# Hopfield preparation: a three-batch turn on VectorE, sums of squares by tokens, inverse roots transposed by TensorE

### Which function is being tuned?

```python
x = layernorm(hidden)                    # outer norm, kept as h for the residual
x = layernorm(h) * ln_w + ln_b
q = (x @ Wq + bq).reshape(B, S, 16, 8)   # B = 8 batches, S = 512 tokens
k = (x @ Wk + bk).reshape(B, S, 16, 8)
v = (x @ Wv + bv).reshape(B, S, 16, 8)
q = q / max(norm(q, axis=-1), 1e-12)     # one norm for each token and head of 8 features
k = k / max(norm(k, axis=-1), 1e-12)
```

### Which lines change?

VectorE's turn now works on three batches: it norms batch b+1, and between the steps of that norm it multiplies and subtracts for batch b-1 (units, rests) and takes values and sums of batch b. TensorE makes the sums of squares with tokens on the partitions, 16 columns for each tile of 128 tokens, so that the sums of q and k together are 128 x 128 numbers; the exponential spreads each over the 8 features of its head, and TensorE turns the result back into the feature layout, where VectorE reads it from PSUM. ScalarE's copies of batch b-1 go between its steps for batch b. The stores of each of the three parts count on a semaphore of their own, so that a part waits only for its own stores. The later stages are the same.

```diff
+    if squared:
+        squared()
 ...
-        inv = [sc.sb(f"{n}_inv", [P, S]) for n in "qk"]
+        inv, spread_inv = sc.sb("inv", [P, 2 * NT, NH]), sc.sb("spread_inv", [P, 2 * NT, NH, HD])
 ...
-        ss_ps = [sc.ps(f"{n}_ss", [P, S]) for n in "qk"]
+        ss_ps = sc.ps("ss", [P, 2 * NT, NH])
+        inv_ps = [sc.ps(f"{n}_inv_ps", [P, NT, P]) for n in "qk"]
 ...
                 def values(b):
-                    for n, name in enumerate("qk"):
-
-                        dve.wait_ge(PE.sem, PE.at(b, f"{name}_ss"))
-                        dve.tensor_scalar(inv[n][:, :], ss_ps[n][:, :], 1e-24, None, ALU.max).then_inc(*DV(f"{name}_ss"))
                     dve.wait_ge(PE.sem, PE.at(b, "v"))
                     dve.tensor_tensor(v[:, bass.ds(b * NT, NT), :], v_ps[:, :, :],
                                       PACK_A.of(wt, "bv").unsqueeze(1).to_broadcast([P, NT, D]), ALU.add)\
                        .then_inc(*DV("v"))
 
+                def sums(b):
+                    dve.wait_ge(PE.sem, PE.at(b, "ss"))
+                    dve.wait_ge(AC.sem, AC.at(b - 1, "inv"))
+                    dve.tensor_scalar(inv[:, :, :], ss_ps[:, :, :], 1e-24, None, ALU.max).then_inc(*DV("ss"))
+
                 def units(b):
                     for n, name in enumerate("qk"):
-                        dve.wait_ge(AC.sem, AC.at(b, f"{name}_inv"))
-                        dve.tensor_tensor(unit[n][:, :], inv[n][:, :], qk[n][:, :], ALU.mult)\
-                           .then_inc(*DV(f"{name}_unit"))
-
-                def project(b, more):
-
-                    if more:
-                        norm_h(b + 1)
-                        norm_x(b + 1, lambda: values(b))
-                    else:
-                        values(b)
-                    units(b)
+                        dve.wait_ge(PI.sem, PI.at(b, f"{name}_inv"))
+                        dve.tensor_tensor(unit[n][:, :], inv_ps[n][:, :, :].rearrange("p t c -> p (t c)"), qk[n][:, :],
+                                          ALU.mult).then_inc(*DU(f"{name}_unit"))
+
+                def rests(b):
                     for n, name in enumerate("qk"):
-                        dve.wait_ge(AC.sem, AC.at(b, f"{name}_p0"))
+                        dve.wait_ge(A0.sem, A0.at(b, f"{name}_p0"))
                         dve.wait_ge(PR.sem, PR.at(b - 1, f"{name}_rest2"))
                         dve.tensor_tensor(rest[n][:, :], unit[n][:, :], part[n][0][:, :], ALU.subtract)\
-                           .then_inc(*DV(f"{name}_rest"))
-                    dve.wait_ge(DV.sem, DV.at(b, "k_rest"))
+                           .then_inc(*DU(f"{name}_rest"))
 
                 dve.wait_ge(first_in, 16)
                 norm_h(0)
                 norm_x(0)
                 dve.wait_ge(loaded, 16)
                 dve.wait_ge(rest_in, 17)
-                with nc.vector.Fori(0, B - 1) as b:
-                    project(b, True)
-                project(B - 1, False)
+                norm_h(1)
+                norm_x(1, lambda: values(0), lambda: sums(0))
+                with nc.vector.Fori(1, B - 1) as b:
+                    norm_h(b + 1, lambda: units(b - 1), lambda: rests(b - 1))
+                    norm_x(b + 1, lambda: values(b), lambda: sums(b))
+                units(B - 2)
+                rests(B - 2)
+                values(B - 1)
+                sums(B - 1)
+                units(B - 1)
+                rests(B - 1)
+                dve.wait_ge(DU.sem, DU.at(B - 1, "k_rest"))
 ...
-                norms(0)
-                with nc.gpsimd.Fori(0, B - 1) as b:
-                    norms(b + 1)
-                    thirds(b)
+                for b in range(2):
+                    root(b, "h")
+                    root(b, "x")
+                with nc.gpsimd.Fori(1, B - 1) as b:
+                    root(b + 1, "h")
+                    thirds(b - 1)
+                    root(b + 1, "x")
+                thirds(B - 2)
                 thirds(B - 1)
 ...
+                def turn_in(b):
                     pe.wait_ge(DN.sem, DN.at(b, "x_out"))
                     pe.wait_ge(AC.sem, AC.at(b - 1, "xt"))
                     for t in range(NT):
                         mm = pe.transpose(xt_ps[:, t, :], xn[:, t, :], ident)
                     mm.then_inc(*PE("xt"))
+
+                def turn_inverse(b):
+
+                    pe.wait_ge(AC.sem, AC.at(b, "inv"))
+                    for n, name in enumerate("qk"):
+                        pe.wait_ge(DU.sem, DU.at(b - 1, f"{name}_unit"))
+                        for t in range(NT):
+                            mm = pe.transpose(inv_ps[n][:, t, :], spread_inv[:, n * NT + t, :, :].rearrange("p h d -> p (h d)"), ident)
+                        mm.then_inc(*PI(f"{name}_inv"))
+
+                def products(b):
                     pe.wait_ge(AC.sem, AC.at(b, "xt"))
                     for n, name in enumerate("qk"):
                         pe.wait_ge(AC.sem, AC.at(b - 1, f"{name}_sq"))
 ...
                         mm = pe.matmul(v_ps[:, t, :], xt[:, t * P:(t + 1) * P], PACK_A.of(wt, "wv"),
                                        start=True, stop=True)
                     mm.then_inc(*PE("v"))
+                    pe.wait_ge(DV.sem, DV.at(b - 1, "ss"))
                     for n, name in enumerate("qk"):
                         pe.wait_ge(AC.sem, AC.at(b, f"{name}_sq"))
-                        pe.wait_ge(DV.sem, DV.at(b - 1, f"{name}_ss"))
-                        pe.matmul(ss_ps[n][:, :], headsum, qk2[n][:, :], start=True, stop=True)\
-                          .then_inc(*PE(f"{name}_ss"))
+                        for t in range(NT):
+                            mm = pe.matmul(ss_ps[:, n * NT + t, :], qk2[n][:, t * P:(t + 1) * P],
+                                           headsum.rearrange("p (h d) -> p h d", d=HD)[:, :, 0], start=True, stop=True)
+                    mm.then_inc(*PE("ss"))
+
+                turn_in(0)
+                products(0)
+                with nc.tensor.Fori(1, B) as b:
+                    turn_in(b)
+                    turn_inverse(b - 1)
+                    products(b)
+                turn_inverse(B - 1)
 ...
-                def batch(b, more):
+                def turned_in(b):
                     act.wait_ge(PE.sem, PE.at(b, "xt"))
                     act.wait_ge(PE.sem, PE.at(b - 1, "v"))
                     act.activation(xt[:, :], xt_ps[:, :, :].rearrange("p t c -> p (t c)"), ACT.Identity,
                                    bias=PACK_A.of(wt, "ln_b"), scale=PACK_A.of(wt, "ln_w")).then_inc(*AC("xt"))
+
+                def raw_and_square(b, n):
+                    name = "qk"[n]
+                    bias = PACK_A.of(wt, f"b{name}")
+                    act.wait_ge(PE.sem, PE.at(b, name))
+                    act.wait_ge(DU.sem, DU.at(b - 1, f"{name}_unit"))
+                    act.activation(qk[n][:, :], qk_ps[n][:, :], ACT.Identity, bias=bias).then_inc(*AC(name))
+                    act.wait_ge(PE.sem, PE.at(b - 1, "ss"))
+                    act.activation(qk2[n][:, :], qk_ps[n][:, :], ACT.Square, bias=bias).then_inc(*AC(f"{name}_sq"))
+
+                def inverse(b):
+                    act.wait_ge(DV.sem, DV.at(b, "ss"))
+                    act.activation(inv[:, :, :], inv[:, :, :], ACT.Ln).then_inc(*AC("log"))
+                    act.wait_ge(AC.sem, AC.at(b, "log"))
+                    act.wait_ge(PI.sem, PI.at(b - 1, "k_inv"))
+                    act.activation(spread_inv[:, :, :, :], inv[:, :, :].unsqueeze(3).to_broadcast([P, 2 * NT, NH, HD]),
+                                   ACT.Exp, scale=-0.5).then_inc(*AC("inv"))
+
+                def first_part(b, n):
+                    name = "qk"[n]
+                    act.wait_ge(DU.sem, DU.at(b, f"{name}_unit"))
+                    act.wait_ge(stored[0], b * 16 * stores_of(0) + 1)
+                    act.activation(part[n][0][:, :], unit[n][:, :], ACT.Copy).then_inc(*A0(f"{name}_p0"))
+
+                def second_part(b, n):
+                    name = "qk"[n]
+                    act.wait_ge(DU.sem, DU.at(b, f"{name}_rest"))
+                    act.wait_ge(stored[1], b * 16 * stores_of(1) + 1)
+                    act.activation(part[n][1][:, :], rest[n][:, :], ACT.Copy).then_inc(*A1(f"{name}_p1"))
+
+                def batch(b, late, more):
+                    turned_in(b)
                     if more:
                         square_h(b + 1)
-                    for n, name in enumerate("qk"):
-                        bias = PACK_A.of(wt, f"b{name}")
-                        act.wait_ge(PE.sem, PE.at(b, name))
-                        act.wait_ge(DV.sem, DV.at(b - 1, f"{name}_unit"))
-                        act.activation(qk[n][:, :], qk_ps[n][:, :], ACT.Identity, bias=bias).then_inc(*AC(name))
-                        act.wait_ge(PE.sem, PE.at(b - 1, f"{name}_ss"))
-                        act.activation(qk2[n][:, :], qk_ps[n][:, :], ACT.Square, bias=bias).then_inc(*AC(f"{name}_sq"))
```

(100 more changed lines are left out.)

### Where does the old version spend its time?

One profiled execution on the slowest core, in us unless ns is written; L12 is line 12 of the kernel. 1 busy time (PEld: TensorE's weight loads), 2 busy tenths in 40 slices (PEclk: granted clock), 3 DMA queues, 4 the chain that ended last, 5 costly groups with the idle time before them and its releaser, 6 DMA issues. The chain is left out here.

```text
span 2885.7 us, 44190 instructions
## 1 busy us (share of the span) xinstructions
PE 1978.1 (69%) x10732; PEld 674.0 (23%) x10732; DVE 2045.7 (71%) x4222; ACT 1281.0 (44%) x1571; POOL 911.7 (32%) x1072
## 2 busy tenths in 40 slices
PE   4479999998667888861316766666676588887622
PEld 2112222211232222241201111111132222222321
DVE  6637777778576787757266888989935677776671
ACT  5778999995433454500014333333123335554000
POOL 2210000000132333310227888888811313332102
PEclk7789999999777999955657777777688789998555
DMA  4332111111142111120300000000001411110203
GB/s 150 90 92 62 57 53 56 56 38 32 48 113 56 46 47 42 36 91 0 106 0 0 1 0 0 0 0 0 0 0 44 130 40 46 46 47 30 87 0 106
DMA packets 131987, 133.56 MB, mean 46 GB/s; under 512 B 18240, under 2 KB 120768, under 8 KB 131648
## 3 DMA queue, kind: packets, MB, share of 16 engines
q1 hardware_dynamic: 130624, 129.95, 15.4%
q0 software_dynamic: 1280, 2.62, 0.3%
HBM read 68.80 MB, written 57.02 MB: 44 GB/s over the span
## 5 line engine op out<-in xcount | busy, mean ns | idle before, releaser
L606 ACT ACTIVATE h_pr<-h_s 128x1024 f32<-128x1024 f32 x512 | 498.0, 1022 | 97.5 <-PE h_s L645 86.2
L945 ACT ACTIVATE layer_attn_pr<-layer_attn_s 128x1024 f32<-128x1024 f32 (+2 forms) x384 | 327.7, 882 | 335.1 <-PE layer_attn_s L995 334.8
L699 DVE TENSOR_REDUCE h_top<-h_m 128x1 f32<-128x512 f32 x512 | 333.7, 681 | 104.7 <-PE h_m L622 103.8
L2317 POOL TENSOR_TENSOR all_v<-ss_st,ss_c_sb 128x512 f32<-128x512 f32 x256 | 328.7, 1296 | 75.3 <-DVE ss_st L2254 71.5
L930 POOL TENSOR_SCALAR_AFFINE_SELECT layer_attn_pr<-layer_attn_pr 128x256 f32<-128x256 f32 (+1 forms) x384 | 185.5, 483 | 497.2 <-ACT layer_attn_pr L945 497.0
L967 PE MATMUL layer_attn_m<-layer_attn_ks,layer_attn_qs 64*128 64x128 bf16 (+3 forms) x1024 | 278.4, 315 | 50.0 <-DVE layer_attn_top L1075 37.6
L1075 DVE CUSTOM_DVE_ANT_0 layer_attn_masked_m<-layer_attn_m,layer_attn_ramp 128x384 bf16<-128x384 f32 (+1 forms) x512 | 303.2, 614 | 13.2 <-PE layer_attn_m L967 6.1
L2254 DVE TENSOR_TENSOR_SCAN ss_st<-ss_decay,ss_u 128x512 f32<-128x512 f32 x256 | 310.0, 1211 | 0.0
L658 PE MATMUL h_o<-h_pr,h_vq 128*32 128x512 f32 x2048 | 274.5, 608 | 0.5 <-ACT h_pr L606 0.5
L645 PE MATMUL h_s<-h_qs,h_ks 64*128 64x512 bf16 x1024 | 222.9, 386 | 6.9 <-ACT h_pr L606 5.6
L1071 DVE TENSOR_REDUCE layer_attn_top<-layer_attn_m 128x2 f32<-128x256 f32 (+1 forms) x256 | 142.9, 560 | 104.0 <-PE layer_attn_m L971 98.9
(11 more groups left out here) (349 smaller groups left out, 3185.1 us busy)
## 6 DMA issues: line engine op xcount, KB each, us to landing
layer_attn_qs<-stack_q SPq DMA_DIRECT2D x128, 98.0 KB
h_ks<-stack_k SPq DMA_DIRECT2D x128, 96.0 KB
stack_q<-heads_layer_q_part SPq DMA_DIRECT2D x96, 128.0 KB, 2.3
stack_k<-heads_layer_k_part SPq DMA_DIRECT2D x96, 128.0 KB, 2.3
layer_attn_ks<-stack_k SPq DMA_DIRECT2D x128, 96.0 KB
expert_planes<-layer_experts_in_zeros SPq DMA_DIRECT2D x16, 512.0 KB, 2.9
h_qs<-stack_q SPq DMA_DIRECT2D x64, 98.0 KB
stack_q<-heads_h_q_part SPq DMA_DIRECT2D x48, 128.0 KB, 2.3
```

The costliest lines, as they stand in the source:

```text
L606: act.activation(pr[2 * (p % 2) + p2][:, :, :], s_ps[p2][:, :, :], ACT.Exp, scale=1.0)\
L699: dve.tensor_reduce(top[g % 2][:, j % 2, j // 2, qt:qt + 1], m_ps[(g + n) % 2][:, :], AX.X, ALU.max, negate=True).then_inc(m_read, 1)
L945: act.activation(pr_of(g, u)[:, :, 0:w], s_ps[u % 2][:, :, 0:w], ACT.Exp, scale=SCALE)\
L2317: pool.tensor_tensor(hc[j % HC], st[j % STATES][:, :], c_sb[f][:, :], ALU.mult)\
```

### How fast was the old version?

| what | value |
|---|---|
| time, median of 3 (range) | 2891.19 us (2886.99 to 2901.08) |
| the profiled execution: its own time | 2887.43 us |
| its span | 2885.7 us |
| busy VectorE / TensorE / ScalarE / GpSimd over the span | 71% / 69% / 44% / 32% |
| first operation of the attention after the stage (start) | 151.48 us |

### What was predicted before the run?

The prediction took a chain from engine to engine to bound the Hopfield preparation, with no engine full. Seven turns saving 26 us, less an end longer by about 2, net 24: 2867 us, range 2855 to 2880.

### What happened to the run time?

Run time went down by 0.64%.

| | before | after |
|---|---|---|
| time, median (range), 5 runs each | 2891.19 us (2886.99 to 2901.08) | 2875.57 us (2871.23 to 2879.40) |
| ratio after / before, 95% interval | | 0.9936 [0.9917, 0.9956] |
| the profiled execution: its own time | 2887.43 us | 2871.23 us |
| its span | 2885.7 us | 2869.3 us |
| first operation of the attention (end of the stage) | 151.48 us | 130.35 us |

The kernel is faster by a little: the ratio of 0.9936 is 18.5 us of 2891, and the medians lie 15.6 us apart. In the profiled executions the spans differ by 16.4 us, and the stage is 21.1 us shorter. From one x leaving VectorE to the next the turns took, from the timeline: before 11.32 and then six times 16.68 to 16.71; after 10.63, 13.98, 12.78, and then four times 13.68 to 13.70.

The account below looks back on a forecast made before the run.

Parts of the forecast that it names:

- its two terms: Hopfield preparation: seven turns saving 26 us in all, and an end longer by about 2; net 24.
- a chain through the engines: Hopfield preparation: engine-to-engine dependencies, not a full engine, bound one batch's 16.69 us; x waits from 108.94 to 113.83.
- shorter maxima: VectorE's norm: two 512-column maxima of 0.69 us each become one of 128 columns, about 0.25.
- a shorter log and a shorter exponential: ScalarE's norm: four logs and exponentials become one short log and one exponential of 1024 columns, 1.02 us.
- about 2.2 us of transpositions: TensorE in each turn: eight new transpositions, priced at twice the four of 1.11 us.
- a turn of 13.0 us: Preparation, one batch from x to x: 12.6 us followed through the steps, plus 0.4 for GpSimd's third parts.
- 0.4 for VectorE meeting GpSimd's third parts: Each turn: 0.4 us added because the third parts on GpSimd now overlap other work of VectorE.
- the rest of the turn: Each turn without the 0.4: sums, exponential, units, root, h and second centring, reaching the next x at 12.6 us.
- seven turns that save 3.7 us each: Preparation's turns: 7 x 3.7 = 26 us saved.
- an end longer by 2: End of preparation: about 2 us more, as the last column sums wait behind copies and the roots turn back after.
- a ring of 17.5 us through ScalarE's fixed order: Each turn: exponential, transposition, unit, copy, rest and projection take 17.5 us, giving 2900 us with the longer end; slower 0.05.

### Why was the prediction right, and which terms were off?

The main cause: the new order of the turn, the work on one batch from one normalised x to the next. With the three-batch turn alone, and the sums of squares left as they were, the kernel took 2866.17 us, 0.9916 [0.9898, 0.9935] of the kernel before, and the stage, which ends where the attention starts, ended 26.1 us earlier (125.42 against 151.48). The short sums of squares and the turning back of the roots, put alone into the old turn, made it slower, 1.0019 [1.0004, 1.0034], and the stage 7.4 us longer. The whole change, 0.9936 [0.9917, 0.9956] with 21.1 us off the stage, is the order's gain less the 4.9 us that the short sums cost in the new order.

The direction and its reason were right; that the net came out within 3 us of the forecast is in part luck, since its two terms were off to opposite sides.

- Forecast: no engine is full, and a chain through the engines bounds the turn, with ScalarE's copies of the batch before in front of the next turned x. Right. The wait from x leaving VectorE to ScalarE taking up its transposition fell from 4.89 us to 1.36, and the turn by 3.0 us, while VectorE's busy time fell by 0.95 and ScalarE's by 1.25. In the new turn this wait isn't the limit any more: with the old sums it is 2.44 us, and the turn is shorter, 12.87. One reading was off: in the kernel before, VectorE waited for only one of ScalarE's two first copies, 0.29 us ahead of the rest of q.
- Forecast: 2867 us, 2855 to 2880. The median was 2875.57, inside the range and 8.6 us above the likeliest time. The net gain was forecast at 24 us; the stage gave 21.1 and the whole time 15.6 by the medians, 18.5 by the ratio.
- Forecast: shorter maxima, a shorter log and a shorter exponential among what the change brings, and about 2.2 us of transpositions as what it adds, without a price for the two together. On balance they cost time. VectorE's two long maxima (0.69 each) ran while it waited for GpSimd's root anyway; with one of 0.29 it stands idle for 0.80 there. ScalarE's exponential does end earlier after x, at 1.30 us against 2.53 for the second one in the new turn with the old sums, but the units wait for the transpositions and start 2.59 us after x, not 2.04. In the new turn the short sums cost 0.82 us a turn: 13.69 against 12.87.
- Forecast: a turn of 13.0 us, with 0.4 for VectorE meeting GpSimd's third parts (the third bf16 part of each unit vector, split off on GpSimd). The steady turn took 13.69. The step that was mis-sized is that 0.4: with the third parts cut to 8 columns the turn fell to 12.74, so the meeting costs 0.95; the rest of the turn had been forecast at 12.6. One such meeting in the kernel before had already held an operation for 0.91 us (1.60 against 0.69), more than the 0.4 allowed for. A VectorE operation of 0.17 us took 1.12, since GpSimd's third part had started 0.06 us ahead of it.
- The Trainium skill, "SBUF — State Buffer", section "Who interferes with whom", says that VectorE and GpSimd share a pair of ports under an exclusive lock, and that whoever comes second blocks until the first is done. The trace agrees, both ways round: the 0.17 us operation ended at 74.70, GpSimd's at 74.66; and GpSimd's root, started under VectorE's two-input subtractions, took 1.43 us against 1.01. The same section of the Trainium skill excepts reductions on this chip, and here too the reduction at 72.86 took its usual 0.69 us while a third part was running (71.94 to 73.56).
- Forecast: seven turns that save 3.7 us each, 26 in all, and an end longer by 2. Both terms were off, the first by nearly 7 us and the second by nearly 4 the other way. The first of the seven has no batch before it to finish, so it lasted 11.32 us before and 10.63 after and saved 0.7; the other six saved 2.7 to 3.9, together 19.3 with the first. The end, from the last x to the attention, came out 1.9 us shorter (25.85 to 23.99), because there too the turned x no longer waits behind the copies of the batch before. The forecast's reason for a longer end holds for the short sums: alone in the old turn they made the end 29.08 us, and the new order alone 23.46.
- The rival that would have made it slower, a ring of 17.5 us through ScalarE's fixed order, did not show: the steady turn took 13.69, and ScalarE was busy for 10.46 us of it.
- What is left open: the profiled executions lost 4.7 us of the stage's gain later. The first pass of the attention of the layer of attention and experts took 5.5 us longer at a granted clock of 0.91 instead of 0.93. In the four other kernels that were run, with stages of 123 to 159 us, it took 356 to 359 us. That the change has a part in it isn't shown. The separate counts of stores, which the change brings too, weren't run alone.

### What carries over to other kernels?

Take a change with two ideas apart: here the reordering was worth 26 us and the cheaper arithmetic, which looks like saved work on two engines, cost 5 of them. Before shortening an operation, see what its engine waits for next: two maxima that run in the shadow of another engine's root are free, and a shorter log that needs a transposition behind it makes the chain longer. When a reordering moves small VectorE operations, look for what GpSimd does at that moment, and lay the two so that VectorE comes first, as in the one turn here that took 12.78 us.

### What did the runs show of the hardware that had not been expected?

- A VectorE operation on 128 x 4 numbers takes 0.17 us alone and 1.12 us when GpSimd's third part (1.14 us, two inputs in SBUF) starts 0.06 us ahead of it. When VectorE starts first, its operations keep their 0.17 and 0.69 us and GpSimd's third part stretches to 1.55. The order was worth 0.90 us: 12.78 in one turn of the kernel, 13.69 in the next ones. In the longer turns GpSimd's last third part started 0.46 us earlier after x, behind matmuls of q that took 1.12 us and not 1.91 at a higher granted clock (0.95 against 0.56). That the faster matmuls set off the meeting is read from these turns; no run holds the clock still.
- The first pass of the attention of the layer of attention and experts, the same instructions each time, took 355.4 to 360.9 us in six profiled executions. A gain of 20 us in 2890 is seen more sharply at the end of its own stage than in the total.
